# A pairwise interaction tower: sixteen turned slots a tile, and transposes and dense layers by 64 rows through the ring of T

## The diff under test

Of the 32 slots of a tile sixteen are turned instead of twelve: four cross slots become turned, in another order of slots, and the sums of a tile come in four bursts of four slots. The dense inputs of the first layer then lie beside the upright results in z, and psZ only holds the sums; it gets a second bank, and psE is gone. Transposes and dense layers take places in the ring of T among the slots (a "turn"). Each transpose and each block of a dense layer is split in two halves by rows of 64 that go to different banks of the place; a dense layer comes in two parts, the second one slot later. The last slot's pairs are ordered so that six matmuls do them instead of eight, and VectorE multiplies them in two instructions. VectorE's reductions and the bursts get lags from tables, and VectorE reduces seven columns of the first and second slots instead of eight. At the start TensorE multiplies zeros into psZ; the loads of K wait until slots ten before have their products, and the dense layers' weights are loaded after the first tile's products.

```diff
-SUM_LAG = 5
+SUM_LAG = (5, 6, 6, 7)
 LAST_SUM_LAG = 3
+REDUCE_LAG = (1, 2, 2, 1, 2, 1, 2, 1)
 QUAD = 32
...
 ORDER = ("first second",
-         "turned0 cross0 cross0 turned0 first second",
-         "turned0 cross1 turned1 cross0 cross0 turned1 cross1 turned0 first second",
-         "cross0 cross1 turned2 cross0 turned1 turned2 cross0 cross1 turned2 cross0 turned1 turned2 first second")
+         "cross0 turned0 turned0 cross0 first second",
+         "turned0 turned1 cross0 cross1 turned0 turned1 turned0 turned1 first second",
+         "turned0 cross1 turned2 cross0 cross1 turned2 turned0 turned1 turned2 turned0 cross1 turned2 first second")
 PAUSE_AFTER = 4
-EVAC_LEAD_0 = 3
+WARM_UP = {-1: 22, 1: 1, 2: 1, 3: 1, 4: 1}
+EVAC_LEAD_0 = 2
 EVAC_LEAD = 1
-DVE_SHARE = {"cross": 6, "first": 8, "second": 8}
-LAST_SHARE = {30: 9, 31: 11}
+LAYER_LEAD = 0
+DVE_SHARE = {"cross": 6, "first": 7, "second": 7}
+LAST_SHARE = {30: 7, 31: 11}
 K_LEAD = 3
-MIXED_CROSS = (0, 1, 3)
-TR_STEP = (-4, -1, 2, 15)
-Z_STEP = 3
-MLP_STEP = {("l1", 0): (1, 9), ("l1", 1): (1, 18), ("l1", 2): (1, 23), ("l1", 3): (2, 6),
-            ("l2", 0): (2, 10), ("l2", 1): (2, 18), ("l3", 0): (2, 22)}
-LAST_STEP = {("l1", 0): (1, 10), ("l1", 1): (1, 13), ("l1", 2): (1, 18), ("l1", 3): (1, 20),
-             ("l2", 0): (1, 21), ("l2", 1): (1, 27), ("l3", 0): (1, 28)}
+K_AHEAD = 10
+TR_STEP = (-2, 0, 0, 16)
+Z_STEP = 7
+MLP_STEP = {("l1", 0): (1, 9), ("l1", 1): (1, 22), ("l1", 2): (1, 25), ("l1", 3): (2, 6),
+            ("l2", 0): (2, 9), ("l2", 1): (2, 22), ("l3", 0): (2, 26)}
+LAST_STEP = {("l1", 0): (1, 8), ("l1", 1): (1, 12), ("l1", 2): (1, 13), ("l1", 3): (1, 18),
+             ("l2", 0): (1, 20), ("l2", 1): (1, 24), ("l3", 0): (1, 27)}
...
-                              [[(f[i + 4 * k], f[j + 4 * k]) for k in (0, 1) for i, j in ((2, 1), (0, 2), (0, 3))],
-                               [(f[i + 4 * k], f[j + 4 * k]) for k in (0, 1) for i, j in ((1, 0), (3, 1), (3, 2))]]))
+                              [[(f[i], f[j]) for i, j in ((2, 0), (2, 1), (4, 5), (4, 6), (0, 1), (0, 3))],
+                               [(f[i], f[j]) for i, j in ((3, 1), (3, 2), (5, 6), (5, 7), (7, 4), (7, 6))]]))
...
-    assert at == 2 * P and not pieces
-    return columns, dense_at
+    return columns, list(range(at, 2 * P))
...
+    reduces_by = {}
+    for t in range(TILES):
+        for n, some in enumerate(REDUCES[t]):
+            lag = REDUCE_LAG[n] if t < TILES - 1 else 1
+            reduces_by.setdefault(NS * t + some[-1] + lag, []).append((t, some))
...
-    burst_at = {NS * t + TURNED[BURST * n + BURST - 1] + (LAST_SUM_LAG if t == TILES - 1 else SUM_LAG): (t, n)
+    burst_at = {NS * t + TURNED[BURST * n + BURST - 1] + (LAST_SUM_LAG if t == TILES - 1 else SUM_LAG[n]): (t, n)
...
+    layers = [n for n, (_, what, *_) in enumerate(turns) if what not in ("tr", "z")]
+    assert all(later[0] > turns[n][0] for n in layers for later in turns[n + 1:n + 2])
+    turns_by = {}
+    for n, (at, *use) in enumerate(turns):
+        turns_by.setdefault(at, []).append((n, *use))
+    ring = []
+    for at in range(-1, STEPS):
+        if at >= 0:
+            ring.append(at)
+        ring += [-1 - n for n, use in enumerate(turns) if use[0] == at]
+    place_in_ring = {x: n for n, x in enumerate(ring)}
+    assert len(ring) == STEPS + len(turns) and ring[-3:] == [STEPS - 3, STEPS - 2, STEPS - 1]
...
-        psE = ctx.enter_context(nc.psum_tensor("psE", [P, BANK], F32))
-        psZ = ctx.enter_context(nc.psum_tensor("psZ", [P, BANK], F32))
+        psZ = ctx.enter_context(nc.psum_tensor("psZ", [P, 2, BANK], F32))
...
         def s_ring(t, s):
-            return (NS * t + s) % T_RING
+            return place_in_ring[NS * t + s] % T_RING
+        def two_banks(n):
+            return T[:, place_in_ring[-1 - n] % T_RING, :].rearrange("p (x c) -> p x c", x=2)
...
+                if s > K_AHEAD:
+                    sp.wait_ge(t_ready, s - K_AHEAD)
                 load_k(s)
...
-            sp.wait_ge(z_zero, 1)
-            load_dense(0)
-            load_dense(1)
-            sp.wait_ge(gathered_0[STACKS - 1], 16 * 2)
+                    load_dense(0)
+                    load_dense(1)
+            sp.wait_ge(t_ready, NS)
             sp.dma_start(w1[:, :, :], W1.rearrange("(k p) m -> p k m", p=P)).then_inc(weights_in, 16)
...
+            def empty(n, what, t, m):
+                act.wait_ge(turn_done, n + 1)
+                if what in ("tr", "z"):
+                    if what == "tr":
+                        unit = UNITS[t][m]
+                        blocks, to = len(unit), eT[:, t % 2, unit[0]:unit[-1] + 1, :]
+                    else:
+                        at = MLPS[MLP_OF[t]].index(t) * P
+                        blocks, to = ZB, zT[:, MLP_OF[t] % 2, 0:ZB, at:at + P]
+                    last = nc.scalar.activation(to.rearrange("p k (x b) -> p x k b", b=D),
+                                                two_banks(n)[:, :, 0:blocks * D].rearrange("p x (k b) -> p x k b", b=D), ACT.Copy)
...
+            empty_by, step = {}, -1
+            for n, (at, *use) in enumerate(turns):
+                step = max(step, at - (EVAC_LEAD_0 if at < NS else LAYER_LEAD if n in layers else EVAC_LEAD))
+                empty_by.setdefault(step, []).append((n, *use))
...
-                    rights = bass.AP(right.tensor, right.offset, [list(right.ap[0]), [D, 2], [4 * D, 2], [1, 3 * D]])
-                    last = nc.vector.tensor_tensor(p.rearrange("p x (k m) h -> p x k (m h)", k=2),
-                                                   ts[:, :, 0:6, :].rearrange("p x (k m) h -> p x k (m h)", k=2), rights, ALU.mult)
+                    def rights(f, *steps):
+                        return bass.AP(right.tensor, right.offset + f * D, [list(right.ap[0]), *map(list, steps)])
+                    nc.vector.tensor_tensor(p[:, :, 0:4, :].rearrange("p x (k m) h -> p x k (m h)", k=2),
+                                            ts[:, :, 0:4, :].rearrange("p x (k m) h -> p x k (m h)", k=2),
+                                            rights(0, (D, 2), (5 * D, 2), (1, 2 * D)), ALU.mult)
+                    last = nc.vector.tensor_tensor(p[:, :, 4:6, :], ts[:, :, 4:6, :], rights(1, (3 * D, 2), (2 * D, 2), (1, D)), ALU.mult)
...
+            nc.vector.memset(prod_t[:, TURNED_RING - 1, 0:BANK], 0.0).then_inc(zeros_0, 1)
...
+            def free_place(at):
+                if at >= T_RING:
+                    x = ring[at - T_RING]
+                    if x >= 0:
+                        pe.wait_ge(mult_done, x + 1)
+                    else:
+                        pe.wait_ge(turn_out, -x)
+            def transpose_rows(o, source):
+                for x in (0, 1):
+                    rows = slice(x * D, x * D + D)
+                    last = nc.tensor.matmul(o[:, x, :], source[rows], ident[rows, rows], is_transpose=True, start=True, stop=True)
                 return last
...
+            def use_turn(n, what, t, m):
+                at = place_in_ring[-1 - n]
+                free_place(at)
+                banks = two_banks(n)
+                if what == "tr":
+                    if t > 0:
+                        pe.wait_ge(gathered[t % 2][m], 16 * GF * ((t + 1) // 2))
+                    for k, x in enumerate(UNITS[t][m]):
+                        if t == 0:
+                            pe.wait_ge(gathered_0[x], 16 * 2)
+                        last = transpose_rows(banks[:, :, k * D:(k + 1) * D], E[:, t % 2, 2 * x:2 * x + 2, :].rearrange("p f h -> p (f h)"))
+                elif what == "z":
+                    pe.wait_ge(dve_reduced, reduces_of(len(UPRIGHT) * (t + 1)))
+                    pe.wait_ge(act_reduced, len(UPRIGHT) * (t + 1))
+                    pe.wait_ge(dense_in[t % 2], 16 * (t // 2 + 1))
+                    for k in range(ZB):
+                        last = transpose_rows(banks[:, :, k * D:(k + 1) * D], z[:, t % 2, k * P:(k + 1) * P])
+                else:
+                    wait_inputs(what, t, m)
+                    dense_half(n, what, t, m, 0).then_inc(half_done, 1)
+                    return
+                last.then_inc(turn_done, 1)
+            def change_over(n, what, x, m):
+                pe.wait_ge(half_done, layers.index(n) + 1)
+                dense_half(n, what, x, m, 1).then_inc(turn_done, 1)
...
+            def layer(part, banks, half, w, source, blocks):
+                for k in range(blocks):
+                    for x in (0, 1):
+                        rows, to = slice(x * D, x * D + D), x ^ part
+                        last = nc.tensor.matmul(banks[:, to, 0:half], w(k)[rows], source(k)[rows, to * half:(to + 1) * half],
+                                                start=(part == 0 and k == 0), stop=(part == 1 and k == blocks - 1))
                 return last
...
-                if n == 0 and t > 0:
-                    pe.wait_ge(z_block_out, t)
-                if n == 0:
```

(142 more changed lines are left out.)

71 lines of the change are left out of this document (22 added, 49 removed).

## What the kernel has to compute

```python
e = jnp.stack([tbl_f[ids[:, f]] for f in range(32)], axis=1)        # 2048 x 32 x 64
p, q = e[:, ROW_IDX], e[:, COL_IDX]                                 # 496 pairs i < j
z = jnp.einsum('bne,hne,bnh->bn', p, kernel, q)                     # kernel: 64 x 496 x 64
h = jnp.concatenate([z, dense_ctx], axis=1)                         # 2048 x 512
h = jnp.maximum(h @ W_top1 + b_top1, 0.0)                           # 512 -> 512
h = jnp.maximum(h @ W_top2 + b_top2, 0.0)                           # 512 -> 256
y = h @ W_top3                                                      # 256 -> 1
```

## The kernel as it stood

| | |
|---|---|
| time, median of 3 runs | 962.95 us (962.61 to 965.31) |
| profiled execution, time and span | 960.87 us, 959.0 us |
| TensorE matmuls busy | 821.4 us (86%) |
| TensorE weight loads busy | 539.0 us (56%) |
| VectorE busy | 732.4 us (76%) |
| ScalarE busy | 732.1 us (76%) |
| GpSimd busy | 489.8 us (51%) |
| chain that ended last | PE 69%, issue 11%, DVE 10%, ACT 4% |
| granted TensorE clock, mean | 0.986 |

### One profiled run, no edit

How to read it: one execution, slowest core, us unless ns; L and a number is a source line. 1 busy time by engine, 2 the same in 40 slices (tenths; PEclk the granted TensorE clock), 3 DMA queues, 4 the chain that set the end, 5 groups by cost and what they waited for, 6 DMA issues and landing times.

```text
span 959.0 us, 23068 instructions
## 1 busy us (share of the span) xinstructions
PE 821.4 (86%) x7700; PEld 539.0 (56%) x7700; DVE 732.4 (76%) x679; ACT 732.1 (76%) x5535; POOL 489.8 (51%) x527
## 2 busy tenths in 40 slices
PE   3457989988899988998899888988889989898998
PEld 2234655655565656555566555655566555565766
DVE  1258787888778887887778887887888877778876
ACT  0248877888788787797878877887787977788785
POOL 7855555555455555555455555555555555555100
PEclk9999999999999999999999999999999999999999
DMA  4821111111011111111011111111101100111000
GB/s 117 278 84 21 20 20 20 21 21 22 18 22 20 21 20 20 21 21 19 20 21 20 21 19 21 21 20 21 21 18 21 22 19 19 20 21 22 8 1 1
DMA packets 29048, 28.38 MB, mean 30 GB/s; under 512 B 15609, under 2 KB 16642, under 8 KB 28930
## 3 DMA queue, kind: packets, MB, share of 16 engines
q0 software_dynamic: 16384, 16.81, 9.1%
q1 hardware_dynamic: 12546, 10.11, 3.5%
HBM read 26.87 MB, written 0.01 MB: 28 GB/s over the span
## 4 chain that ended last, share of the span: by engine, by line
PE 69%; issue 11%; DVE 10%; another core or an unknown queue 4%; ACT 4%; POOL 1%; DMA 0%; DVEq 0%; POOLq 0%
PE T L612 28%; PE T L600 17%; PE psZ L632 12%; PE psE L559 8%; ACT prod L415 3%; DVE prod_t L469 3%; PE psE L547 3%; DVE prod L487 3%; DVE z L508 2%; DVE prod L490 1%; DVE prod L495 1%; POOL E L350 1%; PE psZ L627 1%; PE psE L554 0%
## 5 line engine op out<-in xcount | busy, mean ns | idle before, releaser
L415 ACT ACTIVATE prod<-prod 128x64 f32<-128x64 f32 x2684 | 646.1, 247 | 82.0 <-DVE prod L487 47.9
L350 POOL DMA_INDIRECT E<-tbl,idx x512 | 484.3, 946 | 405.4 <-DVE prod_t L469 151.9
L415 ACT ACTIVATION_READ_ACCUMULATOR prod<-prod 128x1 f32 x2684 | 517.0, 193 | 12.8 <-issue 12.4
L612 PE MATMUL T<-kst,eT 64*128 64x512 f32 (+3 forms) x2304 | 349.0, 426 | 45.5 <-issue 21.9
L469 DVE TENSOR_TENSOR prod_t<-T,eT 128x1024 f32<-128x1024 f32 x192 | 232.9, 1220 | 135.6 <-remote 76.7
L600 PEld LDWEIGHTS T<-eT,kst 64*128 64x128 f32 x3072 | 200.0, 192 | 120.8 <-issue 51.6
L600 PE MATMUL T<-eT,kst 64*128 64x128 f32 x3072 | 226.2, 285 | 37.4 <-DVE prod_t L469 22.3
L487 DVE TENSOR_TENSOR prod<-T,E 128x1024 f32<-128x1024 f32 x192 | 230.7, 1218 | 24.0 <-PE T L612 14.5
L612 PEld LDWEIGHTS T<-kst,eT 64*128 64x128 f32 x2304 | 176.7, 192 | 114.6 <-issue 62.2
L508 DVE TENSOR_REDUCE z<-prod 128x12 f32<-128x768 f32 (+2 forms) x161 | 168.4, 1046 | 0.0
L632 PE MATMUL psZ<-prod_t,ones 128*32 128x256 f32 x1536 | 125.9, 385 | 28.1 <-issue 26.1
(11 more groups left out here) (41 smaller groups left out, 77.5 us busy)
## 6 DMA issues: line engine op xcount, KB each, us to landing
E<-tbl,idx POOLq DMA_INDIRECT x512, 2.5
kst<-K_T SPq DMA_DIRECT2D x28, 256.0 KB, 3.1
w<-W_top SPq DMA_DIRECT2D x1, 1024.0 KB
kst<-K_T SPq DMA_DIRECT2D x4, 192.0 KB, 3.1
w<-W_top SPq DMA_DIRECT2D x1, 512.0 KB
z<-dense_ctx SPq DMA_DIRECT2D x16, 8.0 KB
idx<-ids SPq DMA_DIRECT2D x1, 240.0 KB
y_out_dram<-y SPq DMA_DIRECT2D x7, 1.0 KB
```

The lines of the kernel that those rows point to most:

```text
L350: nc.gpsimd.indirect_dma_start(out=E[:, u, f, :], out_offset=None, in_=tables[f], in_offset=bass.IndirectOffsetOnAxis(ap=idx[:, t, f:f + 1 ...
L415: last = nc.scalar.activation(x, x, ACT.Copy, accum_out=z[:, t % 2, Z_COLUMNS[s][m]:Z_COLUMNS[s][m] + 1])
L612: last = nc.tensor.matmul(T[:, s_ring(t, s), bank + m * D:bank + (m + w) * D], eT[rows, t % 2, i // 2, :], kst[rows, at + m * D:at + (m + ...
```

## Expected

The prediction took TensorE to bound the steady stretch, loosely. From 963 us it added 13 us of TensorE work, took off 32 us of waits and 4 us at the start: 940 us, between 912 and 966 us.

## Measured

Slower: a run takes 4.7% more time than it did.

The changed kernel takes 1008.71 us (median of 10 runs, 1004.95 to 1013.31), the kernel before 964.18 us beside it: ratio 1.047, interval 1.044 to 1.050. It is slower by some 45 us. The profiled execution took 1004.72 us.

The account below looks back on a forecast made before the run.

Parts of the forecast that it names:

- 32 us of waits: TensorE's waits for places in the ring of T: about 2.0 us a tile expected to go, 32 us in all.
- the lighter load of ScalarE and VectorE: Each tile, ScalarE loses 32 of 168 accumulations (7.7 us), VectorE 32 reduced columns; off the path, but shortening TensorE's ring waits.
- sixteen turned slots gain: Steady tiles: net about +0.8 us of TensorE work each, 13 us in all, outweighed by 32 us less waiting.
- the 1.4 us that halving them was to save: TensorE's transposes of E in each tile: half of their time removed, 1.4 us.
- The strongest way to a slower kernel: About 8.5 turn places a tile wait for ScalarE, delaying next products some 0.3 us each: 41 us, 997 us; slower 0.20.
- halves save transposes: TensorE in each tile: half of the transposes of E go, 1.4 us; about 0.3 us from transposes of z and last pairs.
- as many as before: Dense layers on TensorE: they stream as many columns as before, so no time was added or removed for them.
- a burst costs 3.3 us a tile: Fourth burst of sums on TensorE in each tile: 2.7 us, with 0.6 us of idle before it.
- the start gains 4 us: At the start, loading K with its slots and the dense weights after the first tile saves some 4 us, a guess.

## Afterwards

### Why the prediction was wrong

The main cause: the transposes and dense layers ("turns") in the ring of T, in two halves of 64 rows. They cost 0.022 of the time for the ring and 0.023 for the halves, 43 us together; the whole change cost 45 us, as the slots' gain of 7 us and some 9 us for the start and the steps of the turns nearly cancel. Step by step: with sixteen turned slots, turns in a bank of their own by 128 rows and the start of before, the kernel took 956.7 us (0.993 of the time before); with the ring alone put in (the freed bank goes to psZ), 975.7 us (1.015); with the changed start and the changed steps of the turns as well, 988.5 us (1.024); with the halves, which is the change, 1008.7 us (1.047).

- **That 32 us of waits would go, while the turns in the ring cost nothing in the sum: wrong, and this is the step that failed.** The forecast was that TensorE would wait for VectorE 2.0 us a tile less. In the changed kernel these waits are 36.3 us over a stretch of 690 us, against 37.8 us before: 3.1 us a tile in both. With the turns in a bank of their own they were 18.0 us, or 1.5 us a tile, so most of the relief was there; with the ring alone put in they rose to 48.8 us. By the code, a turn holds one of three places until ScalarE has emptied it, so TensorE may run one product less ahead, and must wait for VectorE's multiply sooner; some 39 of the 48.8 us stand at most two places behind a turn. The share of ScalarE was small: with 128 rows no wait row of the ring names it.
- **That the lighter load of ScalarE and VectorE shortens the waits: hardly.** With as much work taken from both in the kernel before, and nothing else, the time fell by 4 us, 0.3 us a tile, and the waits for VectorE from 37.8 to 35.8 us. So the lighter load alone is not what brings the relief. Which of the new slots, their order and the new lags brought it where the turns had their own bank, no run shows.
- **That sixteen turned slots gain: right in sign, and small.** The rest of the change without its turns and start is 0.7% faster. It has whole transposes; without the 1.4 us that halving them was to save, the forecast's terms give 2.2 us more work a tile and 2.0 us less waiting. In that kernel TensorE is busy 52.2 us a tile instead of 50.3, and waits 1.6 us less for VectorE.
- **That the turns were a risk: named, but priced wrongly.** The strongest way to a slower kernel was set at 0.3 us of waiting for ScalarE for each turn, 41 us in all, and 997 us. The ring costs 21 us, and VectorE, not ScalarE, is what TensorE waits for. That 41 us lies near the 43 us of ring and halves is luck.
- **That halves save transposes: right in work, wrong in time.** TensorE is busy for 50.1 us a tile, as little as before, in spite of the fourth burst; with 128 rows it was 52.0 us. But a layer's second part must follow the end of its first. In the changed kernel TensorE waits in 13 places of those 690 us, for 18.6 us, each time before a second part, and for 9.7 us more until ScalarE has emptied a turn. With 128 rows both are gone. The prediction counted the columns of the dense layers ("as many as before") and not this hand-over. The six longest of these waits, of 2.1 to 2.2 us, stand behind the products of a tile's last slot. One of them (TensorE, VectorE and ScalarE, other rows left out):

```profile
649.67 1.06 PE L591 MATMUL T<-zT,w 64*128 64x128 f32 x16
...
650.56 0.84 PE L637 MATMUL T<-kst,eT 64*128 64x128 f32 x12
...
653.48 0.97 PEld L591 LDWEIGHTS T<-zT,w 64*128 64x128 f32 x16 [2.27 <-remote]
653.48 1.16 PE L591 MATMUL T<-zT,w 64*128 64x128 f32 x16 [2.08 <-remote]
653.59 0.69 DVE L500 TENSOR_TENSOR prod<-T,E 128x512 f32<-128x512 f32 x1 [1.85 <-remote]
...
654.69 0.47 ACT L398 ACTIVATE h1T<-T,b1c 128x256 f32<-128x256 f32 x1 [1.91 <-PE T L591]
```

The second part starts 2.08 us after the last product, though the first part's last record ended before that product did. VectorE's multiply of the same product starts 0.11 us after the second part. What released the two the trace does not show ("remote"), so why they start so late stays open. That the halves cost 22 us is measured; that the wait between the parts is the main share of it is argued from these rows, and from a kernel that ran the second part right behind the first: it took 1022.2 us.

The Trainium skill ("TensorEngine Tiling (Array Packing)", Gotcha 1: PSUM Pressure) says that different row tiles write to different banks, can't access the same bank at the same time, and must be synchronised by the program. The wait between the parts is the program's way of doing that; no run here tried the parts without it.

- **That a burst costs 3.3 us a tile (2.7 us and 0.6 us idle): too much.** A fourth burst put into the kernel before cost 0.9 us a tile: TensorE was busy 1.7 us longer, and idle 0.8 us less.
- **That the start gains 4 us: wrong.** With the whole start of before the changed kernel took 998.9 us, 0.006 of the time less: the new start costs some 6 us, barely clear of noise. Loading K with its slots and the weights later does nothing by itself (1008.8 us with that undone).

### What to carry to other kernels

When an engine hands places to another through a ring of three, a guest that holds a place takes away lead: price it by the waits for the consumer of the ring, not only by how long the guest's own emptying takes. Take these waits as an upper bound: with the ring put in they grew by 2.5 us a tile, and a tile by 0.9 us. Halving a matmul's rows saves stream time, but count the wait between the parts and the longer hold of the place against it: here they outweighed a saving of 1.9 us a tile. And when a step of an old schedule is reused in an experiment, look for a wait that it made itself before believing the time: with the turns back in their own bank at the old steps, the transposes of z waited 26.1 us over 690 us, and the kernel took 998.5 us; with these steps moved, and the start of before, it took 956.7 us.

### What the runs showed of the hardware

In the changed kernel TensorE's clock fell to its lower level eleven times in the 690 us, in the kernel before six times, and each time TensorE had just stood still. The granted clock was 0.97 of full speed over that stretch, against 0.99 before. Around the wait shown above (stretch and its length; matmuls, weight loads, VectorE, ScalarE and GpSimd busy; granted clock):

```profile
651.40:653.50 2.10, 0.02 (x2) 0.02 (x2) 0.34 (x1) 1.38 (x12) 1.01 (x2) 1.00 0.13 23
653.50:655.50 2.00, 1.45 (x22) 1.34 (x24) 1.88 (x3) 0.81 (x4) 0.62 (x1) 0.98 0.09 16
655.50:658.80 3.30, 3.30 (x33) 3.30 (x34) 1.23 (x1) 3.28 (x28) 0.32 (x1) 0.50 0.09 12
658.80:665.00 6.20, 6.20 (x89) 5.07 (x88) 4.88 (x5) 3.06 (x23) 3.79 (x4) 1.00 0.09 19
```

Two microseconds of standing still, and soon after 3.3 us at half clock (1.2 GHz). In all it was 41 us at half clock, against 20 before, so the difference is worth at most some 10 us in that stretch, if all of it lay on the path. It explains neither the price of the ring nor that of the halves: the granted clock was 0.99 in both kernels that differ by the ring alone, and 0.97 in both that differ by the halves alone.

The Trainium skill ("TensorE: Matmul & The Clock Gate", Part 1) says that the gate passes either all pulses or half of them; the rows agree, with 1.00 and 0.50.

The zero products at the start ran from 1.46 us for 12.43 us and sped up on the way: nine matmul records between 3 and 6 us, fourteen between 6 and 9 us. But the clock did not stay (the stretches behind them, in the same columns):

```profile
12.00:24.00 12.00, 6.51 (x41) 4.69 (x39) 1.23 (x1) 0.60 (x1) 9.84 (x12) 0.71 0.61 146
24.00:60.00 36.00, 12.63 (x54) 7.33 (x56) 5.69 (x6) 6.61 (x51) 23.27 (x27) 0.50 0.30 82
```

From 24 to 60 us, where TensorE was busy for only 12.6 us, it was granted 0.50; in the changed kernel with the start of before, without zero products, it was 0.53 there. A clock won ahead of a stretch with little work was lost in it.
